# A grouped convolution on TensorE in four passes of one image instead of two passes of two, spread over six attention stages, with the weights of two x shifts interleaved

**Profile.** How to read it: one execution, slowest core, us unless ns; L and a number is a source line. 1 busy time by engine, 2 the same in 40 slices (tenths; PEclk the granted TensorE clock), 3 DMA queues, 4 the chain that set the end, 5 groups by cost and what they waited for, 6 DMA issues and landing times.

```text
span 1622.0 us, 28005 instructions
## 1 busy us (share of the span) xinstructions
PE 1320.1 (81%) x7417; PEld 968.6 (60%) x7418; DVE 670.2 (41%) x1896; ACT 599.7 (37%) x1295; POOL 585.6 (36%) x648
## 2 busy tenths in 40 slices
PE   2776969988898999899898777548888889999944
PEld 2364644545454564565456575338877779999832
DVE  3445462225321411441545656444333334444465
ACT  2344451214231221341243444225544445656500
POOL 3222002000000000000374677757777776666600
PEclk9989999999999999999999778569999999999955
DMA  6781524853367758455856312523323233332298
GB/s 58 130 242 53 144 71 134 243 178 109 94 207 230 246 182 262 119 181 160 264 155 208 114 49 86 168 65 102 99 85 87 84 87 92 86 87 81 64 303 318
DMA packets 228408, 232.24 MB, mean 143 GB/s; under 512 B 59625, under 2 KB 193439, under 8 KB 227310
## 3 DMA queue, kind: packets, MB, share of 16 engines
q1 hardware_dynamic: 211438, 197.49, 42.5%
q0 software_dynamic: 16896, 33.86, 6.2%
HBM read 128.96 MB, written 103.61 MB: 143 GB/s over the span
## 4 chain that ended last, share of the span: by engine, by line
PE 53%; POOL 12%; issue 11%; DMA 7%; DVE 7%; SPq 5%; ACT 4%; DVEq 0%; POOLq 0%; ACTq 0%
PE ps L836 19%; PE ps L955 9%; POOL rows_dram L589 9%; PE ps L849 4%; PE ps L965 4%; PE ps L726 3%; PE ps L760 3%; POOL expert_out L602 2%; PE ps L742 2%; DMA arena<-expert_out 2%; SPq L350 2%; PE ps L712 2%; DMA arena<-conv_in 2%; PE ps L716 2%; ACT arena L675 2%
## 5 line engine op out<-in xcount | busy, mean ns | idle before, releaser
L589 POOL DMA_INDIRECT rows_dram<-arena x256 | 252.4, 986 | 642.2 <-DVE arena L1452 556.5
L836 PE MATMUL ps<-arena 128*128 128x512 f32 x768 | 370.6, 608 | 17.2 <-DMA arena<-conv_in 17.2
L602 POOL DMA_INDIRECT expert_out<-arena x272 | 268.1, 985 | 118.2 <-issue 100.7
L955 PE MATMUL ps<-arena 128*128 128x128 f32 x2176 | 269.2, 278 | 0.0
L955 PEld LDWEIGHTS ps<-arena 128*128 128x128 f32 x2176 | 255.9, 193 | 1.3 <-issue 0.5
L836 PEld LDWEIGHTS ps<-arena 128*128 128x128 f32 x768 | 138.3, 194 | 139.5 <-issue 121.1
L1541 DVE TENSOR_TENSOR arena<-arena,ps 128x512 f32<-128x512 f32 x136 | 93.6, 688 | 244.6 <-ACT arena L1169 244.6
L1174 ACT COPY arena<-arena 128x512 f32 x272 | 168.2, 618 | 62.1 <-DMA rows_dram<-arena 28.9
L1169 ACT ACTIVATE arena<-ps 128x512 f32<-128x512 f32 x136 | 81.2, 597 | 177.3 <-PE ps L955 176.4
L965 PE MATMUL ps<-arena 128*128 x1088 | 144.0, 276 | 0.4 <-issue 0.4
L742 PEld LDWEIGHTS ps<-arena 128*128 128x128 f32 x512 | 79.0, 199 | 90.6 <-DVE arena L1236 47.1
(11 more groups left out here) (160 smaller groups left out, 1584.2 us busy)
## 6 DMA issues: line engine op xcount, KB each, us to landing
conv_in<-arena SPq DMA_DIRECT2D x12, 2312.0 KB, 15.4
arena<-conv_in SPq DMA_DIRECT2D x96, 289.0 KB, 3.7
arena<-windows SPq DMA_DIRECT2D x192, 128.0 KB, 2.8
conv_out<-arena SPq DMA_DIRECT2D x96, 256.0 KB, 3.5
arena<-conv_out SPq DMA_DIRECT2D x12, 2048.0 KB, 10.9
arena<-rows_dram SPq DMA_DIRECT2D x272, 65.0 KB
arena<-expert_out SPq DMA_DIRECT2D x32, 512.0 KB, 6.0
arena<-in_x_dram SPq DMA_DIRECT2D x4, 2048.0 KB, 8.4
```

Of the source, the lines that this page charges most:

```text
L589: nc.gpsimd.indirect_dma_start(rows_dram[:, :], bass.IndirectOffsetOnAxis(ap=slot[:, b % 2, k, t:t + 1], axis=0), tokrows[:, b % 2, t], No ...
L602: nc.gpsimd.indirect_dma_start(expert_out[:, :], bass.IndirectOffsetOnAxis(ap=xrow[:, u, k, C:C + 1].bitcast(I32), axis=0), yr[:, u % YRIN ...
L836: product = nc.tensor.matmul(ps[:, g % 2, :], band[:, u, (2 * dx + dy) * PT * BW:(2 * dx + dy + 1) * PT * BW], grid[:, :, dy:dy + GA, dx:d ...
L955: last = nc.tensor.matmul(ps[:, 2 * (u % 2) + n // 2, at_col:at_col + 128], w_up[:, u % 2, k, n * 128:(n + 1) * 128], xt[:, u % 2, k], sta ...
```

**Old kernel.**

| | before |
|---|---|
| median of 3 runs | 1625.41 us (1624.04 to 1626.87) |
| profiled execution | 1623.79 us, span 1622.0 us |
| TensorE matmul busy | 1320.1 us (81%) |
| VectorE, ScalarE, GpSimd busy | 670.2, 599.7, 585.6 us |
| mean granted TensorE clock | 0.918 of full |
| DMA | 228408 packets, 232.24 MB |

**Task.**

```python
qkv = _conv(x, w_qkv, 'VALID')                                        # 384 channels
agg = _conv(qkv, w_dw, [(2, 2), (2, 2)], groups=w_dw.shape[0])        # depthwise 5 x 5
agg = _conv(agg, w_pw, 'VALID', groups=48)                            # 8 channels to 8
ms = jnp.concatenate([qkv, agg], axis=1)
n_heads = ms.shape[1] // (3 * DIM)
t = jnp.swapaxes(ms.reshape(B, n_heads, 3 * DIM, H * W), -1, -2)
q, k, v = relu(t[..., 0:DIM]), relu(t[..., DIM:2 * DIM]), t[..., 2 * DIM:]
v = jnp.pad(v, ((0, 0), (0, 0), (0, 0), (0, 1)), constant_values=1.0)
kv = jnp.einsum('bhnd,bhne->bhde', k, v)
out = jnp.einsum('bhnd,bhde->bhne', q, kv)
out = out[..., :-1] / (out[..., -1:] + EPS)                           # then a 1 x 1 projection, scale, shift, residual
# then, per token: layer norm, gate logits, top 2 of 16 experts, silu(x w1) * (x w2) @ w3, weighted sum, residual
```

**Modification.** The convolution runs in four passes of one image: 192 groups of 256 output columns instead of 96 groups of 512. 32 groups go into each of six attention stages: the first half of images 1, 2 and 3, and the second half of images 0, 1 and 2. GpSimd interleaves the weights of two x shifts in SBUF (12 copies, into parts of x1 and of the ring that are not yet in use), three stores replace 24, and a group reads its weights in one transfer; the matmul takes every second column of them. The ring has four buffers. Stages that convolve use the arrangement of PSUM banks that leaves banks 0 and 1 to the convolution, and the hardware loops over the first two images and over GpSimd's fills are written out.

```diff
-RING = 3
+RING = 4
+PER_STAGE = 32
-    windows = nc.dram_tensor("windows", [2, 3 * C, PT, TW * BW], F32, kind="Internal").ap()
+    windows = nc.dram_tensor("windows", [3 * C, PT, TW * BW * 2], F32, kind="Internal").ap()
-        patch, at = region(at, RING, 2 * OG)
-        sums, at = region(at, RING, 2 * AG)
+        patch, at = region(at, RING, OG)
+        sums, at = region(at, RING, AG)
+        pairs = [x1[:, 2 * TOK + j * PT * TW * BW * 2:][:, 0:PT * TW * BW * 2] for j in range(2)] + [region(ring0, PT * TW * BW * 2)[0]]
         def mixed(half, b):
-            return isinstance(b, int) and (b < 2 if half else b >= 2)
+            return b < B - 1 if half else b > 0
         # SyncE
-            for s in range(2 * PT):
-                for j in range(3):
-                    win = taps[:, j].rearrange("p (y x) -> p y x", y=TW)[:, :, s * DIM:s * DIM + BW]
-                    sp.dma_start(windows[s // PT, kind_rows(j), s % PT].rearrange("c (y x) -> c y x", y=TW), win)\
-                        .then_inc(sm("band_stored"), 16)
+            for j in range(3):
+                sp.wait_ge(sm("pairs_made"), (j + 1) * PT)
+                sp.dma_start(windows[kind_rows(j)].rearrange("c s w -> c (s w)"), pairs[j]).then_inc(sm("band_stored"), 16)
-                for dx in range(2):
-
-                    sp.dma_start(band[:, u, dx * 8 * BW:(dx + 1) * 8 * BW], window_rows(own, dx)).then_inc(sm(f"group_in{u}"), 16)
+                sp.dma_start(band[:, u], window_rows(own)).then_inc(sm(f"group_in{u}"), 16)
+            for b in range(1, B):
+                first = (b - 1) * PER_STAGE
+                if b > 1 and b + 1 < B:
+                    next_image(b)
+                serve(first, first + 6)
+                for j in range(3):
+                    store_conv_in(b, (j,))
+                    serve(first + 6 + j, first + 7 + j)
+                serve(first + 9, first + (PER_STAGE if b < B - 1 else 18))
         # GpSimd
-            with pool.Fori(0, B) as b:
+            fill(0)
+            pool.wait_ge(sm("taps_ready"), 1 + 3)
+            for j in range(3):
+                for s in range(PT):
+                    src = taps[:, j].rearrange("p (y x) -> p y x", y=TW)[:, :, s * DIM:s * DIM + 2 * BW]
+                    dst = pairs[j][:, s * TW * BW * 2:(s + 1) * TW * BW * 2].rearrange("p (y k d) -> p y k d", y=TW, d=2)
+                    nc.gpsimd.tensor_copy(dst, src.rearrange("p y (d k) -> p y k d", d=2)).then_inc(sm("pairs_made"), 1)
+            fill(1)
+            pool.wait_ge(sm("band_stored"), 16 * 3)
+            for b in range(2, B):
+                fill(b)
         # TensorE
-                    product = nc.tensor.matmul(ps[:, g % 2, :], band[:, u, (2 * dx + dy) * PT * BW:(2 * dx + dy + 1) * PT * BW],
-                                               grid[:, :, dy:dy + GA, dx:dx + GA], start=(t == 0), stop=(t == 3))
+                    product = nc.tensor.matmul(ps[:, g % 2, 0:AG], band[:, u, dy * PT * BW * 2 + dx:(dy + 1) * PT * BW * 2:2],
+                                               grid[:, dy:dy + GA, dx:dx + GA], start=(t == 0), stop=(t == 3))
-            with pe.Fori(0, B // 2) as b:
-                first_half_pe(b, b + 1, nothing)
+            first_half_pe(0, 1, nothing)
+            first_half_pe(1, 2, convolve)
-            second_half_pe(2, 1, nothing)
+            second_half_pe(2, 1, convolve)
         # ScalarE
-                        nc.scalar.activation(sums[:, g % RING], ps[:, 0, :], func).then_inc(sm("aggr_act"), 1)
+                        nc.scalar.activation(sums[:, g % RING], ps[:, 0, 0:AG], func).then_inc(sm("aggr_act"), 1)
-                act.wait_ge(sm("band_stored"), 16 * 2 * PT * 3)
+                act.wait_ge(sm("pairs_made"), 3 * PT)
```

More of the change, by code:

```diff
@@ L184, in build @@
         gs = gs[:, :, 0]
-        assert t0 <= ring0 + RING * (2 * 8 * BW + 2 * OG + 2 * AG)
+        assert t0 <= ring0 + RING * (2 * 8 * BW + OG + AG)
         w_up, t0 = region(0, 2, 2, 2 * HID)
@@ L269, in ln_bank @@
         def ln_bank(c, n):
-            return 4 if isinstance(c, int) and c == B - 1 else 4 + 3 * (n % 2)
+            return 4 if c > 1 else 4 + 3 * (n % 2)
         def ln_back_bank(c):
-            return 7 if isinstance(c, int) and c == B - 1 else 0
+            return 7 if c > 1 else 0
         def x1_bank(b, n):
@@ L343, in store_conv_in @@
                         .then_inc(sm("conv_in_stored"), 16)
-            sp.wait_ge(sm("taps_ready"), 1 + 3)
-            for s in range(2 * PT):
-                for j in range(3):
-                    win = taps[:, j].rearrange("p (y x) -> p y x", y=TW)[:, :, s * DIM:s * DIM + BW]
-                    sp.dma_start(windows[s // PT, kind_rows(j), s % PT].rearrange("c (y x) -> c y x", y=TW), win)\
-                        .then_inc(sm("band_stored"), 16)
+            for j in range(3):
+                sp.wait_ge(sm("pairs_made"), (j + 1) * PT)
+                sp.dma_start(windows[kind_rows(j)].rearrange("c s w -> c (s w)"), pairs[j]).then_inc(sm("band_stored"), 16)
             def next_image(b):
@@ L356, in next_image, with window_rows @@
                 load_image(b + 1)
[L358 to L365, removed]
+            next_image(0)
+            store_conv_in(0, range(3))
+            def window_rows(g):
+                rows = windows[g * DIM:(g + 1) * DIM]
+                return bass.AP(rows.tensor, rows.offset, [[TW * BW * 2, DIM * PT], [BW * 2, PT], [1, 8 * BW * 2]])
             def load_group(g):
-                s, own, u = g // GROUPS, g % GROUPS, g % RING
-                for dx in range(2):
-                    sp.dma_start(band[:, u, dx * 8 * BW:(dx + 1) * 8 * BW], window_rows(own, dx)).then_inc(sm(f"group_in{u}"), 16)
-                sp.dma_start(patch[:, u], conv_in[own * DIM:(own + 1) * DIM, :, 2 * s * OG:2 * (s + 1) * OG].rearrange("i s n -> (i s) n"))\
+                v, own, u = g // GROUPS, g % GROUPS, g % RING
+                sp.dma_start(band[:, u], window_rows(own)).then_inc(sm(f"group_in{u}"), 16)
+                sp.dma_start(patch[:, u], conv_in[own * DIM:(own + 1) * DIM, :, v * OG:(v + 1) * OG].rearrange("i s n -> (i s) n"))\
                     .then_inc(sm(f"group_in{u}"), 16)
@@ L382, in serve @@
                 for g in range(first, past):
-                    s, own, u = g // GROUPS, g % GROUPS, g % RING
+                    v, own, u = g // GROUPS, g % GROUPS, g % RING
                     sp.wait_ge(sm("conv_done"), g + 1)
-                    if g + RING < 2 * GROUPS:
+                    if g + RING < B * GROUPS:
                         load_group(g + RING)
                     sp.wait_ge(sm("aggr_dve" if g % 2 else "aggr_act"), g // 2 + 1)
-                    dst = conv_out[own * DIM:(own + 1) * DIM, :, 2 * s * AG:2 * (s + 1) * AG].rearrange("o s n -> s o n")
+                    dst = conv_out[own * DIM:(own + 1) * DIM, :, v * AG:(v + 1) * AG].rearrange("o s n -> s o n")
                     sp.dma_start(dst, sums[:, u]).then_inc(sm(f"aggr_stored{u}"), 16)
@@ L394, in all_stored @@
                     sp.wait_ge(sm(f"aggr_stored{u}"), 16 * len(range(u, past, RING)))
-            next_image(B // 2)
-            sp.wait_ge(sm("band_stored"), 16 * 2 * PT * 3)
-            sp.wait_ge(sm("conv_in_stored"), 16 * 3 * 3)
+            next_image(1)
+            sp.wait_ge(sm("band_stored"), 16 * 3)
+            sp.wait_ge(sm("conv_in_stored"), 16 * 3 * 2)
             for g in range(RING):
                 load_group(g)
[L401 to L409, removed]
+            for b in range(1, B):
[7 more added lines that the diff above has]
+                serve(first + 9, first + (PER_STAGE if b < B - 1 else 18))
+            at = (B - 2) * PER_STAGE + 18
             sp.wait_ge(sm("kv_done0"), B * batches(0))
@@ L412, in _ @@
             sp.wait_ge(sm("conv_in_stored"), 16 * 3 * (B + 1))
-            all_stored(2 * HEADS)
+            all_stored(GROUPS)
             load_agg(0, (1,))
-            serve(40, 42)
+            serve(at, at + 2)
             load_agg(0, (2,))
-            serve(42, 50)
-            all_stored(GROUPS)
+            serve(at + 2, at + 6)
             load_agg(0, (0,))
[L420 to L441, removed]
+            serve(at + 6, (B - 1) * PER_STAGE)
+            for b in range(B - 1):
+                first = (B - 1 + b) * PER_STAGE
+                kv_made, all_made = (b + 1) * GROUPS + 2 * HEADS, (b + 2) * GROUPS
+                mid = max(first + 8, kv_made)
+                serve(first if b == 0 else first + 2, mid)
+                pause(sp, sm("kv_done1"), (b + 1) * NB)
+                all_stored(kv_made)
+                load_agg(b + 1, (1,))
+                serve(mid, mid + 2)
+                load_agg(b + 1, (2,))
+                late = max(first + 26, all_made)
+                serve(mid + 2, late)
+                pause(sp, sm("num_done1"), (b + 1) * UNITS)
+                all_stored(all_made)
+                load_agg(b + 1, (0,))
+                if b < B - 2:
```

(53 more changed lines are left out.)

**Predicted.** TensorE was taken to bound the convolving stages (91% and 93% busy) and GpSimd's scatters the end. 36 us less in the stages, against 11 us for transfers, gave 1600 us, range 1582 to 1626.

**Outcome.** Run time went up by 0.54%.

Measured beside each other, the kernel after takes 1634.34 us (median of 6 runs, 1632.24 to 1642.29) and the kernel before 1627.26 us (6 runs): a ratio of 1.0054, 95% interval 1.003 to 1.0078. It is slower by half a per cent, where 1600 us was forecast.

A forecast was written before the change was run, and what follows sets the result against it.

The forecast's parts named there:

- 36 us less in the six attention stages: Four stages that already convolve lose 27.5 us each; first half of image 1 gains 49, second half of image 2 gains 25.
- the term for transfers: In the convolving stages, doubled weight traffic and half the TensorE time to hide transfers cost 11 us.
- the strongest on the other side: Doubled transfers and big stores starve TensorE about 10 us in each of six stages: 1640 us; slower in all 0.16.
- the sum: Stage lengths added up to the start of the last second half: -36 us there, against 11 us allowed for transfer waits.
- a rest that keeps its length: Stage time besides the convolution's work, taken as 86 us in a first half and 56 us in a second.
- the forecast missed by 22 us: The three second halves of images 0, 1 and 2 together: forecast -30 us, found -8.
- promised 1.72: A convolution group of 256 columns takes half of 3.44 us on TensorE, so 192 groups again take 330 us.
- forecast to balance: Making the interleaved weight pairs on GpSimd replaces 24 small stores and should about balance.
- everything behind the start of the last second half: After 947 us, routing and GpSimd's token scatters move ahead with that start; the expert part stays as it is.

**Why the prediction was wrong.**

The prediction was 1600 us: 36 us less in the six attention stages that now convolve (the first half of images 1, 2 and 3 and the second half of images 0, 1 and 2), and 11 us lost to transfers. Measured was 1634.34 us against 1627.26, ratio 1.0054. Times of the other kernels below come from later sets of runs, in which the kernel before took 1616.7 or 1614.2 us, so they are compared by their ratio to it.

**Main cause: the group transfers fell behind, most of all in the bursts of big stores.** In the first half of each of three images three stores of 2312 KB are issued one group apart, just where the groups now come every 3.5 us instead of 5.2. With the same stores four groups apart, and nothing else changed, the kernel takes 1596.84 us, 0.9852 of the kernel before instead of 1.0054: 33 us. The three parts in which the burst falls (the key-value products of each first half) shrink from 50.4, 50.8 and 47.1 us to 35.7, 36.3 and 35.1 us. The trace shows how, in the first half of image 1: behind the second and the third store, the issue of the next weights on SyncE's queue takes 5.93 and 8.20 us instead of 0.53, the patch behind the latter lands 11.43 us after its own issue, and from 200.0 to 217.8 us TensorE is busy 8.25 us. The Trainium skill, "DMA: Bandwidth & Descriptors", section "Queues, rings and completion order", says that on each DMA engine descriptors are consumed in ring order. The trace agrees: a group's transfers issued behind the stores on the same queue land late. Whether they are late by their place in the queue or by the load on the DMA engines, which are as busy with the stores apart (share 0.98, against 0.94), no run separates; group loads on another queue were not tried.

**The prediction's step that failed is the term for transfers.** It named the mechanism (doubled weight traffic, half the time to hide it, stalls in more stages), took 11 us for it, and gave the case where it eats the whole gain, 1640 us, as the strongest on the other side. That case came. With all group transfers but those of the first four groups left out, and TensorE's work the same, the kernel takes 1571.6 us, ratio 0.9701: 57 us below the kernel after, 40.0 us of them in the first halves of the trace and 19.1 us in the second halves. These 57 us are all that the transfers cost. A part was in the kernel before already, where TensorE was idle 17.2 us for them, so the change added about 40 us (an estimate, 57 less 17) where the sum took 11.

The prediction priced the wait by a row of the chain, a patch that took 10.07 us. Such a row is a transfer from issue to landing, and TensorE works during a part of it: from 314.5 to 331.4 us, the issue and this patch, it was busy 8.94 us:

```profile
314.50:331.40 16.90, 8.94 (x40) 5.43 (x39) 1.98 (x3) 2.79 (x7) 0.00 (x0) 0.88 1.08 297
```

The chain is no measure of the loss afterwards either: it holds about 96 us of group transfers and their issue in the six stages after the change, and 98 us in the kernel with the stores apart, which is 33 us faster.

Doubled weight traffic alone is not the whole: with the weight transfers left out and the patches kept, the time falls by 27 us. In the second halves, which have no big stores, loads of 2048 KB of the convolution's result stand in the same queue, and the longest issue of weights behind one took 4.85, 4.73 and 6.38 us in the three halves. That they cost the 19.1 us was not tested by moving them.

**A step that was missing: PSUM banks.** The sum took a stage as the convolution's work plus a rest that keeps its length. In the last part of a first half (the numerators, the products with the queries), 16 groups of half the size are the same work for TensorE as 8. But two groups now fall where one was, each group still takes a whole one of two banks, and in the six stages TensorE waits 24.7 us for ScalarE's copies out, where there was no such wait. In the first half of image 2 this part grew from 66.0 to 77.1 us. With two groups in one bank, copied out together, it is 66.2 us, and the wait is gone; the whole kernel gains 12 us by that (ratio 0.9981). That kernel also has half as many copies, and which of the two takes the wait away is not shown. A wait like this doesn't stand in a sum of durations: to foresee it, one has to count how many buffers lie between two uses.

Four separately guarded half banks were not tried. The Trainium skill, "PSUM — Partial Sum Buffer", section "PSUM bank collisions raise a hardware error", says that two engines at one bank at once are an error even at disjoint columns, and to guard by bank; no run here shows it. The tried form keeps to it, as TensorE writes both halves before either is read.

**What of the miss the two make up.** The six stages were forecast 36 us shorter and came out 29 us longer, a miss of 65 us, of which 11 were allowed for. By the ratios, spreading the stores gives back 33 us, two groups to a bank 12, and both together 32. In the traces the six stages are 38.3, 20.7 and 46.7 us shorter; these lengths are set against a trace from another set of runs, and a part of them can be the difference of the sets. The 40 us that the transfers added and the 12 of the banks make 52 of the 65; the rest is open. In the second halves the forecast missed by 22 us, and leaving out the group transfers gives back 19.1 there. Both edits in one kernel take 1590.5 us, ratio 0.986, which is no less than the spread alone within the intervals (0.983 to 0.989 and 0.9771 to 0.9932). So the burst is the cause that the times show best; the banks' part rests on the stage lengths and on a ratio of 0.9981 (0.996 to 1.0003) against 1.0054 (1.003 to 1.0078).

**What held.** A group of 256 columns, taken as half of one of 512, does cost TensorE half: its 8 matmuls took 1.74 us in the chain, where 3.44 us for 512 columns promised 1.72. The matmul that takes every second column of its weights pays nothing of note for it (196 ns for a weight load in the middle, against 190). The part of a first half that makes the 384 channels shrank from 43.4 to 32.7 us in image 2, as six groups of half the size should make it. Making the interleaved weights on GpSimd, forecast to balance, looks better than even: the 12 copies took 10.7 us, the wait of 9.3 us that ScalarE had for the 24 small stores is gone, and image 0 was done 8.8 us sooner. No run changed this alone.

**The end did not follow rigidly.** The prediction let everything behind the start of the last second half move with it. That stretch became 11.9 us shorter. Before, GpSimd scattered images 1 and 2 almost without a pause, from 897.3 to about 1071 us, and image 3's routing came 125.8 us after the last second half began, at a mean granted clock of 0.68. After, GpSimd waited for VectorE's routing again, and that routing came 116.9 us after that start, at 0.76:

```profile
967.10:1084.00 116.90, 65.52 (x380) 50.47 (x380) 76.65 (x247) 39.49 (x94) 81.24 (x88) 0.76 0.37 119
```

```profile
946.90:1072.70 125.80, 75.22 (x381) 58.70 (x381) 77.36 (x246) 39.73 (x93) 93.37 (x104) 0.68 0.31 98
```

Why the clock was granted higher there was not isolated.

**What to carry to other kernels.**

Smaller groups keep the same engine work but halve two slacks at once: the time in which a group's transfers must land, and the time in which the other bank's group must be copied out of PSUM. Cost both before the gain: take TensorE's idle time for transfers where big ones share the queue (the chain shows transfers in full, also where TensorE works beside them), and ask what it becomes when the work between them is halved. Where large stores share a queue with small loads that feed TensorE, space them out first; here that alone turned a loss of 0.5% into a gain of 1.5%. Compare like with like, too: the kernel before gains 0.6% by the same spacing (1607.98 us, ratio 0.9943), so only about 0.9% of the 1.5% is the change's (an estimate).

**What the runs showed of the hardware.**

A stall costs twice. These are windows of the kernel after (from and to, length, busy us of TensorE, its weight loads, VectorE, ScalarE and GpSimd, granted clock, DMA share, GB/s): TensorE in the first half of image 1, where the three big stores are issued, at work, in the stall, and right behind it.

```profile
178.00:200.00 22.00, 21.93 (x150) 20.40 (x149) 6.62 (x11) 7.99 (x22) 0.00 (x0) 1.00 0.90 232
200.00:217.80 17.80, 8.25 (x39) 7.06 (x38) 1.71 (x3) 2.39 (x7) 0.00 (x0) 0.74 1.09 266
217.80:222.00 4.20, 4.20 (x11) 3.46 (x12) 0.00 (x0) 0.40 (x2) 0.00 (x0) 0.50 0.77 280
222.00:231.00 9.00, 8.05 (x47) 7.21 (x47) 1.39 (x5) 1.13 (x3) 0.00 (x0) 0.98 0.61 180
```

The granted clock is 1.00 (2.4 GHz) while TensorE is busy 21.93 of 22 us, falls during the stall, in which TensorE is busy 8.25 of 17.8 us, and is 0.50 (1.2 GHz) when the work returns: the same 8 matmuls take 3.78 us there and 1.74 us a little later. The Trainium skill, "TensorE: Matmul & The Clock Gate", section "What's actually happening", says that the throttled state is the default and activity releases it; this stretch agrees.

The issue of a transfer on SyncE's queue, 0.54 us in the median, took up to 9.1 us behind the stores of 2312 KB. The engine that issues is held up, and everything later in its program with it. With the stores apart the longest behind one of them was 3.2 us. Behind the loads of 2048 KB in the second halves it was up to 6.4 us after the change and 6.3 us with the stores apart.
